# Two cross-attention layers: PSUM bank pairs as one row of slots, weighted sums in three visits of four tiles

### Which function is being tuned?

```python
# layer 0                                # layer 1
xs = layernorm(src)                      # (none: keys and values from src itself)
k, v = split(xs @ ed_wkv)                k, v = src @ Wk + bk, src @ Wv + bv
q = layernorm(result) @ ed_wq            q = x @ Wq + bq
w = softmax(q k^T * C**-0.5)             w = softmax(q k^T / sqrt(D))     # per head
result += (w v) @ ed_wproj + b           x = layernorm(x + (w v) @ Wo + bo)
```

### What does the change do?

Transposed context and projected values leave banks 4 to 6 and take turns with the scores on the two bank pairs (0, 1) and (2, 3): 16 slots per item, counted by one semaphore, `slot_read`. Context is transposed for item b+2 instead of b+1, in two parts of 8 and 4 tiles, and read by ScalarE instead of VectorE; values come in the middle of the item, also as 8 and 4 tiles. Six buffers hold exponentials, and the weighted sums run as three groups of four tiles, the last group (8 to 11) within the next item. The row maxima are spread as 16 visits of one or two matmuls. The turned maxima move from bank 7 to bank 6. The first two items and the last six are outside the hardware loop.

```diff
+NB = 6
-    probs = [sb(f"probs{u}", [JP, HT]) for u in range(2)]
+    probs = [sb(f"probs{u}", [JP, HT]) for u in range(NB)]
+    PROLOGUE_SLOTS, ITEM_SLOTS = 6, 16
+    TILE_SLOT = [0, 1, 2, 3, 5, 7, 8, 9, 10, 11, 12, 14]
+    VALUES_SLOT = [4, 6]
+    CTX_SLOT = [13, 15]
...
-    def read_ctxT(dve, q, a):
-        dve.wait_ge(m["transposed"], 3 * q + a + 1 + CREDIT["transposed"])
-        nc.vector.tensor_copy(ctxT[:, JB * a:JB * a + JB], ps[:, 4 + a, 0:JB]).then_inc(m["ctxT_done"], 1)
+    def read_ctxT(act, q, part, k):
+        act.wait_ge(m["transposed"], 2 * q + part + 1)
+        if part == 0:
+            nc.scalar.activation(ctxT[:, 0:2 * JB].rearrange("p (a n) -> p a n", a=2),
+                                 ps[:, 2 * k:2 * k + 2, 0:JB], ACT.Copy).then_inc(m["slot_read"], 1)
+        else:
+            nc.scalar.activation(ctxT[:, 2 * JB:3 * JB], ps[:, 2 * k, 0:JB], ACT.Copy).then_inc(m["slot_read"], 1)
+    def slot_free(pe, index, first):
+        if not first:
+            pe.wait_ge(m["slot_read"], index - 1)
...
+    def tensor_step(pe, b, u, first, kind):     # prepare, kind and guards cut here
+        project_keys(pe, b + 1, 0, 1 - u, False)
+        project_keys(pe, b + 1, 1, 1 - u, False)
+        score(pe, b, u, 0, kind)
+        project_keys(pe, b + 1, 2, 1 - u, False)
+        score(pe, b, u, 1, kind);  maxima(2)
+        score(pe, b, u, 2, kind);  maxima(2)
+        for n in range(8, NT):
+            weighted_sum(pe, b - 1, 1 - u, n, ...)
+        maxima(1)
+        score(pe, b, u, 3, kind);  maxima(1)
+        project_values(pe, b + 1, 0, ...);  maxima(2)
+        score(pe, b, u, 4, kind);  maxima(1)
+        project_values(pe, b + 1, 1, ...);  maxima(1)
+        score(pe, b, u, 5, kind);  maxima(2)
+        for n in range(0, 4):
+            weighted_sum(pe, b, u, n, kind)
+        maxima(1)
+        score(pe, b, u, 6, kind);  maxima(1)
+        score(pe, b, u, 7, kind);  maxima(1)
+        score(pe, b, u, 8, kind);  maxima(1)
+        score(pe, b, u, 9, kind);  maxima(2)
+        for n in range(4, 8):
+            weighted_sum(pe, b, u, n, kind)
+        maxima(1)
+        score(pe, b, u, 10, kind);  maxima(1)
+        transpose_ctx(pe, b + 2, u, 0, ...);  maxima(1)
+        score(pe, b, u, 11, kind)
+        transpose_ctx(pe, b + 2, u, 1, ...)
+        turn_maxima(pe, b + 1)
...
+    def scalar_step(act, b, u, first, kind):    # guards cut here
+        high_keys(act, b + 1, 0, False);  high_keys(act, b + 1, 1, False)
+        exponential(act, b, u, 0, kind, first)
+        high_keys(act, b + 1, 2, False)
+        # exponentials 1 to 3, values part 0, exponential 4, values part 1, exponentials 5 to 10,
+        # context part 0 of b + 2, exponential 11, context part 1 of b + 2
...
     def vector_step(...):                       # guards cut here
+        low_keys(dve, b + 1, 0, False)
         row_statistics(dve, b + 2, u, LATE_TILES)
-        for a in range(2):
-            low_keys(dve, b + 1, a, False)
+        low_keys(dve, b + 1, 1, False)
+        low_keys(dve, b + 1, 2, False)
         variances(dve, b + 2, False)
-        low_keys(dve, b + 1, 2, False)
         for i in range(NM):
+            if i == 5 and not first:
+                read_sums(dve, b - 1, 1 - u)
             maximum(dve, b + 1, i, False)
         join_maxima(dve, b + 1, False)
-        read_sums(dve, b, u)
+        row_statistics(dve, b + 3, 1 - u, EARLY_TILES[0:3])
         maxima_rows(dve, b + 1, 1 - u, first)
-        row_statistics(dve, b + 3, 1 - u, EARLY_TILES)
+        row_statistics(dve, b + 3, 1 - u, EARLY_TILES[3:6])
```

More of the change, by code:

```diff
@@ L942, in join_maxima, with maxima_rows @@
                                 ).then_inc(m["negmax_done"], 1)
-    def maxima_rows(dve, q, u):
+    def maxima_rows(dve, q, u, first):
+        if not first:
+            dve.wait_ge(m["scored"], NT * (q - 1))
         dve.wait_ge(m["max_turned"], q + 1)
@@ L987, in transpose_ctx, with read_values @@
[L987 to L998, removed]
+    def read_values(act, q, u, part, k, first):
+        if part == 0 and not first:
+            act.wait_ge(m["summed"], NT * (q - 1))
+        act.wait_ge(m["v_projected"], 2 * q + part + 1)
+        tiles = 8 - 4 * part
+        nc.scalar.activation(v_op[u][:, 8 * part:8 * part + tiles, 0:H * VH].rearrange(
+                                 "p n (h e) -> p n h e", e=VH)[:, :, :, 0:D],
+                             ps[0:JP, 2 * k:2 * k + tiles // 4, :].rearrange("p b n -> p (b n)").rearrange(
+                                 "p (n h d) -> p n h d", n=tiles, d=D), ACT.Copy).then_inc(m["slot_read"], 1)
@@ new lines, in slot_free, with transpose_ctx @@
+    def slot_free(pe, index, first):
+        if not first:
+            pe.wait_ge(m["slot_read"], index - 1)
+    def transpose_ctx(pe, q, u, part, index, first):
+        k = index[1]
+        slot_free(pe, index[0], first)
+        if part == 0:
+            pe.wait_ge(*source_ready(q, u))
+        for n in range(8 * part, 8 + 4 * part):
+            mm = nc.tensor.transpose(ps[:, 2 * k + n // 4 - 2 * part, JP * (n % 4):JP * (n % 4) + JP], xhat[u][:, n, :],
+                                     s["ident"][0:JP, 0:JP])
+        mm.then_inc(m["transposed"], 1)
@@ L999, in project_keys, with ctx_read @@
+    def project_keys(pe, q, a, u, first):
+        if a < 2:
+            pe.wait_ge(m["slot_read"], ctx_read(q, 0))
+        else:
+            pe.wait_ge(m["slot_read"], ctx_read(q, 1))
+        if not first:
+            pe.wait_ge(m["max_done"], NM * q - 2 + a)
+            if a == 2:
+                pe.wait_ge(m["max_rows"], q)
         nc.tensor.matmul(ps[:, 4 + a, 0:JB], wk[:, :], ctxT[:, JB * a:JB * a + JB],
                          start=True, stop=True).then_inc(m["k_projected"], 1)
+    def ctx_read(q, part):
+        if isinstance(q, int) and q < 2:
+            return [1, 2, 5, 6][2 * q + part]
+        return slot(q - 2, CTX_SLOT[part]) + 1
@@ L1013, in score_for_max, with turn_maxima, project_values, score @@
                          ).then_inc(m["max_scored"], 1)
-    def turn_maxima(pe, q, b):
+    def turn_maxima(pe, q):
         pe.wait_ge(m["negmax_done"], q + 1)
[L1018 to L1024, removed]
+        nc.tensor.transpose(ps[0:SM, 6, 0:128], negmax[:, :], s["ident"][:, :]).then_inc(m["max_turned"], 1)
+    def project_values(pe, q, part, index, first):
+        k = index[1]
+        slot_free(pe, index[0], first)
+        for n in range(8 * part, 8 + 4 * part):
+            mm = nc.tensor.matmul(ps[0:JP, 2 * k + n // 4 - 2 * part, C * (n % 4):C * (n % 4) + C],
                                   ctxT[:, JP * n:JP * n + JP], wv[:, :], start=True, stop=True)
         mm.then_inc(m["v_projected"], 1)
-    def score(pe, b, u, n):
+    def score(pe, b, u, n, kind):
         if n == 0:
-            pe.wait_ge(m["copied"], CPY * (b + 1) + CREDIT["copied"])
+            pe.wait_ge(m["copied"], CPY * (b + 1))
             pe.wait_ge(m["q_op_done"], G * (b + 1))
             pe.wait_ge(m["max_rows"], b + 1)
-        pe.wait_ge(m["exped"], NT * b + n - 1 + CREDIT["exped"])
+        index, k = tile_slot(b, n, kind)
+        slot_free(pe, index, False)
         for g in range(G):
-            mm = nc.tensor.matmul(ps[0:JP, 2 * (n % 2) + g // 2, GT * (g % 2):GT * (g % 2) + GT],
+            mm = nc.tensor.matmul(ps[0:JP, 2 * k + g // 2, GT * (g % 2):GT * (g % 2) + GT],
                                   k_op[u][:, g, JP * n:JP * n + JP],
@@ L1061, in cross_attention @@
     EARLY_TILES, LATE_TILES = range(0, 6), range(6, NT)
[L1062 to L1080, removed]
-        if prepare:
[L1082 to L1093, removed]
-        if prepare:
[L1095 to L1099, removed]
-        if prepare:
-            for a in range(3):
-                read_ctxT(dve, b + 1, a)
+    def tensor_step(pe, b, u, first, kind):
+        prepare = kind != "last"
+        done = iter(range(NM))
+        def maxima(count):
+            if prepare:
+                for _ in range(count):
+                    score_for_max(pe, b + 1, 1 - u, next(done))
+        if prepare:
+            project_keys(pe, b + 1, 0, 1 - u, False)
+            project_keys(pe, b + 1, 1, 1 - u, False)
+        score(pe, b, u, 0, kind)
+        if prepare:
+            project_keys(pe, b + 1, 2, 1 - u, False)
+        score(pe, b, u, 1, kind)
+        maxima(2)
+        score(pe, b, u, 2, kind)
+        maxima(2)
+        if not first:
+            for n in range(8, NT):
+                weighted_sum(pe, b - 1, 1 - u, n, "no context" if kind == "last" else "full")
+        maxima(1)
+        score(pe, b, u, 3, kind)
+        maxima(1)
+        if prepare:
+            project_values(pe, b + 1, 0, (slot(b, VALUES_SLOT[0]), VALUES_SLOT[0] % 2), False)
+        maxima(2)
+        score(pe, b, u, 4, kind)
+        maxima(1)
+        if prepare:
+            project_values(pe, b + 1, 1, (slot(b, VALUES_SLOT[1]), VALUES_SLOT[1] % 2), False)
+        maxima(1)
```

(212 more changed lines are left out.)

88 lines of the change are left out of this document (41 added, 47 removed).

### Where does the old version spend its time?

How to read it: one execution, slowest core, us unless ns; L and a number is a source line. 1 busy time by engine, 2 the same in 40 slices (tenths; PEclk the granted TensorE clock), 3 DMA queues, 4 the chain that set the end, 5 groups by cost and what they waited for, 6 DMA issues and landing times. The chain is left out here.

```text
span 1993.1 us, 57814 instructions
## 1 busy us (share of the span) xinstructions
PE 1828.4 (92%) x20836; PEld 1330.6 (67%) x20836; DVE 1491.2 (75%) x3219; ACT 1091.9 (55%) x1437; POOL 640.6 (32%) x577
## 2 busy tenths in 40 slices
PE   5677479999999999999998599999999999999995
PEld 4444247777777777777776367777777777777774
DVE  3478488888888888888884477777777777777765
ACT  2255435555555555555555545555555555555553
POOL 1388454444444444444440211111111111111103
PEclk9899779999999999999999799999999999999997
DMA  2000045555555555555542255555555555555540
GB/s 54 1 0 0 33 110 126 124 125 124 124 124 122 125 124 124 127 127 127 126 99 48 61 130 125 124 124 124 124 124 122 125 124 124 127 127 127 126 99 19
DMA packets 92216, 206.59 MB, mean 104 GB/s; under 512 B 53533, under 2 KB 59453, under 8 KB 92157
## 3 DMA queue, kind: packets, MB, share of 16 engines
q1 hardware_dynamic: 90188, 204.85, 44.0%
q10 hardware_dynamic: 1968, 0.96, 0.2%
HBM read 51.83 MB, written 0.92 MB: 26 GB/s over the span
## 5 line engine op out<-in xcount | busy, mean ns | idle before, releaser
L964 ACT ACTIVATE c_probs<-ps 125x896 f32<-125x896 f32 x768 | 704.8, 918 | 526.7 <-PE ps L1035 526.7
L934 DVE TENSOR_REDUCE c_part_max<-ps 128x1 f32<-128x500 f32 x1344 | 837.0, 673 | 118.2 <-PE ps L1012 118.2
L1035 PE MATMUL ps<-c_q_op,c_k_op 103*125 103x224 f32 x3072 | 533.1, 296 | 2.8 <-DVE c_q_op L947 2.8
L1049 PEld LDWEIGHTS ps<-c_probs,c_v_op 125*32 125x32 f32 x12288 | 320.4, 109 | 317.0 <-issue 240.6
L1049 PE MATMUL ps<-c_probs,c_v_op 125*32 125x168 f32 (+1 forms) x12288 | 453.8, 265 | 4.2 <-ACT c_probs L964 2.4
L867 POOL TENSOR_TENSOR c_q_op<-c_q_parts,quad_mask 96x224 fp32r<-96x224 f32 x256 | 136.4, 563 | 945.1 <-DMA c_q_parts<-oT_all 862.6
L1035 PEld LDWEIGHTS ps<-c_q_op,c_k_op 103*125 103x125 f32 x3072 | 394.2, 188 | 53.5 <-issue 3.4
L1012 PE MATMUL ps<-c_k_hi,c_q_blk 128*128 128x500 f32 x1344 | 421.9, 400 | 3.2 <-DVE c_k_lo L925 1.5
L1012 PEld LDWEIGHTS ps<-c_k_hi,c_q_blk 128*128 128x128 f32 x1344 | 211.6, 190 | 40.2 <-DVE c_k_lo L925 26.1
L981 ACT ACTIVATE c_v_op<-ps 125x512 f32<-125x512 f32 x192 | 114.7, 600 | 149.6 <-PE ps L1024 149.6
L1024 PE MATMUL ps<-wv,c_ctxT 128*125 128x128 f32 x1536 | 192.2, 277 | 0.0
(11 more groups left out here) (138 smaller groups left out, 1351.0 us busy)
## 6 DMA issues: line engine op xcount, KB each, us to landing
c_k_op<-c_k_hi SPq DMA_DIRECT2D x512, 187.5 KB, 4.6
c_raw<-in_ctx_dram SPq DMA_DIRECT2D x64, 750.0 KB
c_k_op<-c_k_lo SPq DMA_DIRECT2D x256, 187.5 KB, 4.5
c_q_parts<-q_hi SPq DMA_DIRECT2D x512, 7.0 KB, 3.0
c_q_parts<-oT_all SPq DMA_DIRECT2D x256, 7.0 KB, 1.7
x_all<-in_x_dram SPq DMA_DIRECT2D x1, 896.0 KB
out_dram<-p_yb SPq DMA_DIRECT2D x8, 112.0 KB, 1.9
w<-in_L_xattn_ff_w_dram ACTq DMA_DIRECT2D x1, 256.0 KB
```

What stands on the lines that cost most here:

```text
L934: nc.vector.tensor_reduce(part_max[:, i // 3, i % 3:i % 3 + 1], ps[:, 4 + i % 3, 0:JB], AX.X, ALU.max).then_inc(m["max_done"], 1)
L964: nc.scalar.activation(probs[k][:, :].rearrange("p (a n) -> p a n", a=2), ps[0:JP, 2 * k:2 * k + 2, 0:2 * GT], ACT.Exp).then_inc(m["exped" ...
L1035: mm = nc.tensor.matmul(ps[0:JP, 2 * (n % 2) + g // 2, GT * (g % 2):GT * (g % 2) + GT], k_op[u][:, g, JP * n:JP * n + JP], q_op[u][:, g, : ...
L1049: mm = nc.tensor.matmul(ps[32 * g:32 * g + 32, 7, c0:c1], v_op[u][:, n, GH * VH * g + v0:GH * VH * g + v0 + 32], probs[n % 2][:, GT * g + ...
```

### How fast was the old version?

| | value |
|---|---|
| median of 3 runs | 1997.09 us (1994.88 to 1998.43) |
| the profiled execution: its own time / span | 1994.82 us / 1993.1 us |
| busy over the span | TensorE 92%, VectorE 75%, ScalarE 55%, GpSimd 32% |
| busy in 500 to 600 us (layer 0) | TensorE 99.9%, VectorE 87.6%, ScalarE 58.5%, GpSimd 45.1%; granted clock 1.00 |
| busy in 1500 to 1600 us (layer 1) | TensorE 99.9%, VectorE 74.0%, ScalarE 58.3%, GpSimd 15.1%; granted clock 1.00 |
| one exponential, ScalarE, 896 columns | 0.918 us |
| one high-key read, ScalarE, 500 columns | 0.68 us |
| one context read, VectorE, 500 columns | 0.672 us |
| one maximum, VectorE, 500 columns | 0.673 us |
| one value read, ScalarE, 512 columns | 0.600 us |

### What did the forecast say?

TensorE, 99.9% busy, was taken as the limit. Waits less the net gain came to +2.4 us per item in layer 0 and +1.0 in layer 1, taken as 1.8 and 0.6 (31 x 2.4 = 74 us): 2071 us, range 1985 to 2120.

### Did it help?

Slower: a run takes 2.6% more time than it did.

The changed kernel took 2048.02 us (median of 4 runs, 2045.41 to 2049.26) against 1996.15 us beside it: 1.0261 times the time before, 95% interval 1.0244 to 1.0277. The profiled execution took 2049.26 us, its span was 2047.6 us.

A forecast was written before the change was run, and what follows sets the result against it.

The forecast's parts named there:

- A wait of 2.1 us per item of layer 0 for the first maxima: Layer 0: VectorE ends maximum 0 near 7.2 us, TensorE reaches the matmul needing it at 5.1: 2.1 us wait.
- For layer 1 it said 0.7: Same wait for the first maxima in items of layer 1, which have no statistics: 0.7 us.
- 0.3 us for scores paced by exponentials: Both layers: scores paced by ScalarE's exponentials (0.92 us) add about 0.3 us per item.
- 0.4 us for the second transposes behind ScalarE's long read: Both layers: second context transposes wait behind ScalarE's 1000-column read, adding about 0.4 us per item.
- A net gain of only 0.1 to 0.6 us per item from nine visits of weighted sums fewer: TensorE: fewer sum visits save 0.9 to 1.35 us per item, more maxima and transposes take 0.8 back.
- more visits of maxima cost 0.7 us: TensorE: maxima go from 9 to 16 visits; with transposes from one to two, 0.8 us back per item.
- 0.6 more was forecast: Layer 1: waits with the gain off make +1.0 us per item, taken as 0.6 since ScalarE may run ahead.
- +1.8 us per item: Layer 0: figure taken per item instead of +2.4 us, since ScalarE may run ahead.
- a sum of +2.4: Layer 0: waits of 2.1, 0.4 and 0.3 us per item with the net gain off, +2.4 us.
- The opposite outcome that the prediction named: Four tiles run without fixed cost, waits vanish into the queue: 0.7 us gained per item, 1955 us; any faster result 0.20.

### Why was the prediction nearly right, and what it had wrong?

The prediction was 2071 us in a range of 1985 to 2120; 2048 was measured. The main cause it named is the main cause of the outcome. In each item of layer 0 TensorE waits for VectorE, which has statistics (1.25 us) and variances (1.07 us) ahead of the first maximum, while a little later it idles: 2.46 us in an item at half clock, 0.93 in one at full clock. With that work moved behind the fourth maximum and nothing else changed, the kernel took 1972 us instead of 2048, and faster than before (ratio 0.9885). So the reordering as such gains 23 us, and the order of VectorE's list takes 76 away.

Point by point:

- *A wait of 2.1 us per item of layer 0 for the first maxima.* Right, in two places. TensorE is idle for 0.65 and 1.19 us there; from start to start the two maxima begin 1.04 and 1.58 us behind the maximum before them, against 0.24 where nothing waits, which makes 2.1 us. For layer 1 it said 0.7, and that holds as well: the trace shows only 0.31 us idle, but the third maximum begins 0.91 us behind the score (0.43 without a wait) and the fourth 0.59 us behind the third (0.24), 0.8 us together. The second of these waits stands inside the row of a pair and has no bracket.
- *0.3 us for scores paced by exponentials.* Right in size: where ScalarE runs four exponentials without a gap (3.43 us), in an item of layer 1, two scores start 0.94 and 0.81 us behind the score before, against 0.67 for the first: 0.4 us.
- *0.4 us for the second transposes behind ScalarE's long read.* Right: 0.43 us idle, 60 times in the two layers, 0.6 us counted from start to start, as in this row of TensorE's timeline of the changed kernel:

```profile
608.87 0.65 PE L1018 MATMUL ps<-ident,c_xhat 125*128 125x125 f32 x4 [0.43 <-ACT c_ctxT L978]
```

- *A net gain of only 0.1 to 0.6 us per item from nine visits of weighted sums fewer, since each visit of any kind costs 0.1 us, of sums at most 0.15.* This step failed; the term was mis-sized. The fixed part of a visit of sums is about what was assumed (0.13 us), but its neighbours pay too: the matmuls ahead of it and behind it take 0.10 us more each. With the visits of four tiles cut in half, three more per item, the kernel took 2033 us instead of 1972: 0.33 us for each. Nor do more visits of maxima cost 0.7 us: a single maximum between two scores takes 0.24 us and a pair 0.46, so a visit among scores has no fixed cost. That is why layer 1 became faster by 0.6 us per item where 0.6 more was forecast. (The visits went from eleven to three, eight fewer and not nine: the last two tiles shared a visit already.) An estimate from these numbers: 8 x 0.33 = 2.6 us saved in an item of layer 1, less the waits above, 0.8 + 0.6 + 0.4 = 1.8, leaves 0.8, and 0.6 was measured; the last 0.2 was not followed. The Trainium skill, "TensorEngine Tiling (Array Packing)", Key Properties, states that a change of tiling mode drains TensorE. The weighted sums are the matmuls with 32 columns of weights at four places of the array, so the rule fits a part of the 0.33 us at most: 0.10 of it, the dearer score behind, comes behind full-width matmuls in f32 too, so it does not hang on tiling. For the 0.23 us on the way into the sums, the runs here do not tell a change of tiling from the change of number format that happens at the same place: scores and maxima are in fp32r, all other matmuls in f32.
- *What it did not foresee: the clock.* In 19 of the 31 items of layer 0 the granted clock was at half, 1.2 GHz, for 3.4 us or more right behind the waits; such an item took 27.8 us, one without took 26.2. That is 19 x 1.6 = 30 us. With the variances alone moved, the longer wait (1.19 us) was gone, the shorter one (0.73) stayed, no item's clock fell, and the kernel took 1985 us.
- *Nor the first item of layer 1.* It took 34.8 us instead of 26.3 because the first copies of keys were issued behind a load of 750 KB; issued ahead of it, with the time of their issue unchanged, the item took 24.4 and the kernel 2035 us.

That the sum came out so well is luck, because these errors cancel. Layer 0 was forecast at +1.8 us per item, a figure cut down from a sum of +2.4, and came to +1.8; but it is made of waits of about the forecast size (2.1 + 0.6 + 0.4 = 3.1 us against 2.8), a gain of 2.6 where 0.1 to 0.6 was forecast, and a clock loss of 1.0, which together explain 1.5 of the 1.8. Layer 1 was forecast at +0.6 and came to -0.6 apart from its first item. The opposite outcome that the prediction named, waits hidden and 1955 us, is nearly what the kernel does once VectorE's order is mended (1972 us). That cure and the earlier copies of keys were not run together.

Open: why the clock falls in 19 items and not in the other 12, most of which have nearly the same waits (0.77 and 1.17 us in an item without a fall, 0.65 and 1.19 in one with it).

### What carries over to other kernels?

When work moves from the end of an item to its opening, write down for each engine what stands in its list ahead of the first result that the bottleneck needs; an engine that is 75% busy can still be late, and the cure may be to move a block of its list behind the results that are waited for, into its next idle time. Count changes between kinds of matmul, not visits: here going to the 32-column sums and back cost 0.33 us, alternating scores and maxima nothing. Test a batching step with its neighbours: in the old order of this kernel, sums in pairs took only 14 us off, as the maxima then came in bursts and VectorE's five reductions paced the tiles.

### What did the runs show of the hardware?

Waits of 0.65 and 1.19 us, about 1.2 us apart, were followed by a fall of the clock to half in 19 of 31 items, and in 18 of 31 in the kernel with the keys copied earlier, whose layer 0 is the same; with an idle time of 0.73 us alone it never fell between 305 and 1050 us, and a fall cost 1.6 us of an item. The matmuls of a four-tile visit took 2.98 us at 0.51 of the clock and 1.74 at full, with the same DMA traffic and the same GpSimd load. The Trainium skill, "TensorE: Matmul & The Clock Gate", A second HAM failure mode, tells of a kernel that idles briefly and often between groups of matmuls as it cycles through banks, and whose clock swings between its two levels. The trace agrees as far as short idle times go: layer 0 of the changed kernel swings like that with two of them, 1.8 us in an item of 27. What it waits for is VectorE, for low keys and for the reduction that frees a bank. Of the 2.06 us per item that moving the variances gave back, 0.98 was clock (30 us / 31), the rest wait.

Copies of keys of 187.5 KB each, the first issued 0.6 us behind a load of 750 KB, held TensorE for 9.03 us; issued ahead of that load they did not hold it at all.
